# A 16-bit row of column numbers for the one-hots of the ranking stage

## The chip, the cores and the metric

The kernel runs on one core of a Trainium2 chip. The metric is the device time of one execution in microseconds (us), and a comparison goes by the median of several executions. TensorE is PE in the profile (PEld is its weight load), VectorE is DVE, ScalarE is ACT, GpSimd is POOL and SyncE is SP.

## What is computed

The input is a graph of 50,000 nodes with 128 features each and 12,500 edges, given as two lists of node numbers, `src` and `dst`. Four graph layers follow one another, each behind a layer norm and added to what it read:

```python
h = jnp.maximum(_layernorm(x, axis=-1), 0.0)
x = x + _L0_gnn_ref(h, edge_index, edge_attr_32, ...)   # three attention layers over the edges
h = jnp.maximum(_layernorm(x, axis=-1), 0.0)
x = x + _L1_gnn_ref(h, edge_index, L1_gnn_weight, L1_gnn_bias)
h = jnp.maximum(_layernorm(x, axis=-1), 0.0)
x = x + _L2_gnn_ref(h, src, dst, edge_weight)           # three hops of weighted sums
h = jnp.maximum(_layernorm(x, axis=-1), 0.0)
x = x + _L3_gnn_ref(h, edge_index, L3_gnn_W, L3_gnn_b, L3_gnn_W_dict, L3_gnn_b_dict)
```

For the sums over edges the kernel sorts the edges itself. The stage at hand counts how many edges each node has and, for each edge, how many edges before it have the same key. It does that once for `src` and once for `dst`.

## The kernel before

`build` runs the stages one behind the other: `constants`, `ranks`, `node_table`, `dense_first`, then the stages over the edges, then `dense_last`. Between two stages all engines meet at a barrier, so what a stage gains moves all that follows forward.

**The row of numbers.** `constants` lets GpSimd write the numbers 0 to 511 as 32-bit integers in every one of 128 partitions (line 126), and VectorE casts them into `K.iota` (line 147), which line 2085 allocates as 32-bit floats. Nothing but lines 278 and 280 reads `K.iota`.

**The ranking stage.** `ranks` takes the 12,500 edges in 100 tiles of 125 edges, one edge to a partition. A node number is split into a high part (0 to 97) and a low part of 9 bits (0 to 511). For each tile and each of the two keys:

- VectorE shifts a row of node numbers to get the high parts (`pbi`, line 272), and makes two one-hots by comparing `K.iota` with a number that each partition holds for itself: `ohp`, 98 columns, for the high part (line 278) and `ohc`, 512 columns, for the low part (line 280). The result is bf16, the per-partition number is a 32-bit float.
- GpSimd makes the transposed one-hot `ohpt` from `pbi` (line 322).
- TensorE multiplies `ohpt` with the counts so far, `K.cnt` (line 225, two passes in 32 bits, result `look`), and adds the tile's one-hots to the counts in PSUM (line 227). ScalarE copies the new counts to `K.cnt` (line 239).
- VectorE adds up, one tile later, the matches within the tile (line 288) and the looked-up counts that `ohc` selects (line 294). Each of the two has an accumulator read behind it.

The order on VectorE is written out by hand: the three instructions of `src`, those of `dst`, then the two sums of the tile before for `src` and for `dst`. All tiles that engines pass to one another have two buffers, and `look` has two for each key. The first four tiles are written out, the other 96 run in a hardware loop of 24 turns with four tiles each. In the loop, VectorE's queue also computes the addresses and the numbers that its semaphores are compared with.

Of the kernel before, what the change touches and what calls it, by code (L numbers as in the profile page):

```python
# [12 lines left out]

F32, I32, BF16 = mybir.dt.float32, mybir.dt.int32, mybir.dt.bfloat16
ALU, ACT = mybir.AluOpType, mybir.ActivationFunctionType
D = 128
P = 125
# [4 lines left out]
LO = 512  # L22
# [303 lines left out]
def node_table(nc, K):  # L326

    with phase(nc, "table", ["s_tot", "s_carry", "s_tab", "s_out"]) as (block, s):
        info = s.sb("info", [K.NP, LO, 4])
        scan = s.sb("scan", [K.NP, 2, LO])  # L330
        pc = s.ps("pc", [K.NP, 2])

        @block.vector
        def _(v):
            for n, k in enumerate(("src", "dst")):
                nc.vector.tensor_copy(info[:, :, n], K.cnt[k][:])
                nc.vector.tensor_tensor_scan(scan[:, n, :], K.cnt[k][:], K.cnt[k][:], 0.0, ALU.add, ALU.bypass)
            nc.vector.drain().then_inc(s.s_tot, 1)
            v.wait_ge(s.s_carry, 1)
            for n in range(2):  # L340
                nc.vector.tensor_scalar(info[:, :, 2 + n], scan[:, n, :], pc[:, n:n + 1], None, ALU.add)
            nc.vector.drain().then_inc(s.s_tab, 1)

        @block.tensor
        def _(pe):
            pe.wait_ge(s.s_tot, 1)
            for n in range(2):
                last = nc.tensor.matmul(pc[:, n:n + 1], K.carry[0:K.NP, 0:K.NP], scan[:, n, LO - 1:LO], start=True, stop=True)
            last.then_inc(s.s_carry, 1)

        @block.sync
        def _(sp):
            sp.wait_ge(s.s_tab, 1)
            hold(sp, s)
            sp.dma_start(K.info.rearrange("(p c) w -> p c w", c=LO), info[:]).then_inc(s.s_out, 16)
            sp.wait_ge(s.s_out, 16)
# [108 lines left out]
def spread_back(nc, K, at, x):  # L465

    with phase(nc, at, []) as (block, s):
        @block.vector
        def _(v):
            E = K.E  # L470

            nc.vector.scalar_tensor_tensor(out=x[:], in0=K.nlast[:], scalar=-1.0, in1=x[:], op0=ALU.add, op1=ALU.mult)
            v.drain()
            nc.vector.tensor_tensor_scan(x[:, E - 1::-1], K.nlast[:, E - 1::-1], x[:, E - 1::-1], 0.0,
                                         ALU.mult, ALU.subtract)
# [347 lines left out]
def start_form(nc, K, at, bounds):  # L823

    with phase(nc, at, []) as (block, s):
        @block.vector
        def _(v):
            if bounds:
                nc.vector.tensor_scalar(K.nstart[:], K.nstart[:], 2 * BIG, -BIG, ALU.mult, ALU.add)
            else:  # L830
                nc.vector.tensor_scalar(K.nstart[:], K.nstart[:], 0.0, None, ALU.is_gt)
# [1226 lines left out]
def build(nc, a, out):  # L2058
    K = Box()
    K.N, K.E = a["x"].shape[0], a["src"].shape[0]  # L2060
    K.NT, K.NCH = K.E // P, K.E // CH
    K.NI = K.NCH // SLOTS
    assert K.E == K.NI * SLOTS * CH and K.NT <= D
    K.NP = -(-K.N // LO)
    K.x, K.out = a["x"], out
    dram = lambda name, shape: nc.dram_tensor(name, shape, F32, kind="Internal").ap()
    K.info = dram("node_info", (K.NP * LO, 4))
    K.recd, K.recj = dram("records_d", (K.E, REC)), dram("records_j", (K.E, 4))
    K.tab = [dram(f"gat_out{l}", (K.E + 1, D)) for l in range(3)]
    K.tabu, K.taba = dram("gcn_sum", (K.E + 1, D)), dram("hops_sum", (K.E + 1, D))  # L2070
    K.tabe = [dram(f"hop{n}", (K.E + 1, D)) for n in range(2)]
    K.xs, K.xd, K.vs, K.vd, K.h2 = (dram(n, (K.E, D)) for n in ("x_src", "x_dst", "self_src", "self_dst", "h2_dst"))
    K.rows = dram("node_rows", (K.N, ROW))
    with ExitStack() as ctx:
        sb = lambda c, n, shape, dt=F32: c.enter_context(nc.sbuf_tensor("k_" + n, shape, dt))
        K.wl, K.wr, K.we = sb(ctx, "wl", [D, 3, D]), sb(ctx, "wr", [D, 3, D]), sb(ctx, "we", [32, 3, D])
        K.att, K.bcol = sb(ctx, "att", [D, 3, D]), sb(ctx, "bcol", [D, 3])
        K.w1, K.w3, K.wd = sb(ctx, "w1", [D, D]), sb(ctx, "w3", [D, HEADS, D]), sb(ctx, "wd", [D, HEADS])
        K.b1row, K.bdrow, K.eps = sb(ctx, "b1row", [D, D]), sb(ctx, "bdrow", [D, HEADS]), sb(ctx, "eps", [D, 1])
        K.b3s = sb(ctx, "b3s", [3, HEADS + 2, D], BF16)  # L2080
        K.ident, K.identb = sb(ctx, "ident", [D, D]), sb(ctx, "identb", [D, D], BF16)
        K.onesb = sb(ctx, "onesb", [D, D], BF16)
        with ExitStack() as c1:
            K.before, K.carry, K.block2 = sb(c1, "before", [D, D]), sb(c1, "carry", [D, D]), sb(c1, "block2", [D, D])
            K.iota, K.part = sb(c1, "iota", [D, LO]), sb(c1, "part", [D, 1])
            K.cnt = {k: sb(c1, f"cnt_{k}", [K.NP, LO]) for k in ("src", "dst")}
            K.col = {k: sb(c1, f"col_{k}", [P, K.NT]) for k in ("src", "dst")}
            K.occ = {k: sb(c1, f"occ_{k}", [P, K.NT]) for k in ("src", "dst")}
            K.wcol = sb(c1, "wcol", [P, K.NT])
            constants(nc, K, a)  # L2090
            ranks(nc, K, a)
            node_table(nc, K)
            dense_first(nc, K, a)
        with ExitStack() as c2:
            K.nstart = sb(c2, "nstart", [D, K.E], BF16)
            with ExitStack() as c3:
                K.nlast = sb(c3, "nlast", [D, K.E], BF16)

                K.hd = K.u = sb(c3, "hd", [D, K.E])
                flags(nc, K, "flags_d", K.recd, (R_NSTART, R_NLAST), (K.nstart, K.nlast), REC)  # L2100
                start_form(nc, K, "bounds", True)
                for l in range(3):
                    gat(nc, K, a, l)
                    spread_back(nc, K, f"spread{l}", K.hd)
                start_form(nc, K, "factors", False)
                gcn_messages(nc, K)
                spread_back(nc, K, "spread_u", K.u)
                gcn_update(nc, K)
                K.nstartj = K.nlast
                flags(nc, K, "flags_j", K.recj, (J_NSTART,), (K.nstartj,), 4)  # L2110
                for n in range(3):
                    hop(nc, K, n)
            gate_messages(nc, K)
        dense_last(nc, K)
# [23 lines left out]
```

## Time and profile before

| | |
|---|---|
| median of 3 runs | 5365.11 us (5354.57 to 5365.77) |
| profiled execution, its own time | 5365.92 us |
| its span on the core | 5363.9 us |
| mean granted TensorE clock, of full speed | 0.739 |
| PE busy | 3283.6 us (61%) |
| DVE busy | 3443.5 us (64%) |
| ACT busy | 2319.2 us (43%) |
| POOL busy | 2293.4 us (43%) |

The shares are means over stages that have different limits. The ranking stage lies between about 62 and 406 us of the span, which is the second half of the first of the 40 slices of the page and all of the second and third.

### The profile page before, as it was taken

How to read it: one execution, taken by the hardware profiler on the slowest of the kernel's cores; microseconds unless marked ns; L12 is line 12 of the kernel's file. 1: busy time of each engine (PE TensorE's matmuls, PEld its weight loads, DVE VectorE, ACT ScalarE, POOL GpSimd, SP SyncE). 2: the span in 40 equal slices, each digit the busy share in tenths (PEclk: the TensorE clock that was granted, in tenths of full speed). 3: DMA queues.
4: the chain of work that ended last, by engine and by line, in shares of the span. 5: the costliest groups of instructions: out<-in, count | busy, mean ns of one | idle time of the engine just before them, and what ended most of it. 6: DMA issues, size and time to landing. Idle time of an engine off the chain costs nothing. (4 is left out here: it accounts for less than half of the span.)

```text
span 5363.9 us, 59937 instructions
## 1 busy us (share of the span) xinstructions
PE 3283.6 (61%) x11618; PEld 1803.2 (34%) x11618; DVE 3443.5 (64%) x11169; ACT 2319.2 (43%) x5207; POOL 2293.4 (43%) x1913
## 2 busy tenths in 40 slices
PE   4777888886466488483222533332332379999998
PEld 1223444444144244242112522222322333333333
DVE  6994555554476677686445644334545458888888
ACT  2334667665477345252542220001332345555554
POOL 3556556531566153351432527777888810000000
PEclk9997777776588699796555655555555589999999
DMA  2002333332233122122765943434333322222221
GB/s 105 0 0 70 98 100 99 99 99 77 61 85 89 41 54 54 36 62 52 178 159 116 239 92 85 77 75 85 77 82 78 76 76 79 79 79 79 76 78 64
DMA packets 662716, 443.44 MB, mean 83 GB/s; under 512 B 280178, under 2 KB 589407, under 8 KB 662115
## 3 DMA queue, kind: packets, MB, share of 16 engines
q1 hardware_dynamic: 388994, 274.17, 18.1%
q0 software_dynamic: 128000, 96.21, 9.5%
q10 hardware_dynamic: 145475, 70.43, 5.0%
q8 instruction: 74, 1.21, 0.1%
q14 instruction: 173, 1.42, 0.1%
HBM read 233.67 MB, written 210.61 MB: 83 GB/s over the span
## 5 line engine op out<-in xcount | busy, mean ns | idle before, releaser
L1950 PE MATMUL last_ps_z<-k_w,last_at 128*128 128x512 f32 x1568 | 749.9, 611 | 0.0
L2044 DVE SCALAR_TENSOR_TENSOR last_res<-last_zc,last_gate,last_res 128x128 f32<-128x128 f32 (+1 forms) x1960 | 558.6, 347 | 42.3 <-issue 1.8
L599 POOL DMA_INDIRECT gat_g<-gat_out,gat_rec x200 | 251.6, 1258 | 404.0 <-DMA gat_rec<-records_d 318.7
L1950 PEld LDWEIGHTS last_ps_z<-k_w,last_at 128*128 128x128 f32 x1568 | 276.4, 191 | 321.7 <-issue 321.7
L599 POOL DMA_INDIRECT gat_g<-in_x,gat_rec x200 | 259.1, 1296 | 285.1 <-DMA gat_rec<-records_d 188.0
L2005 ACT ACTIVATE last_zc<-last_ps_z 128x768 f32<-128x768 f32 x392 | 319.8, 816 | 65.1 <-PE last_ps_z L1950 45.7
L1213 POOL DMA_INDIRECT hop_g<-hop,hop_rec x200 | 251.4, 1257 | 90.4 <-issue 57.6
L1326 POOL DMA_INDIRECT node_rows<-gate_row,gate_rec x200 | 250.9, 1254 | 61.0 <-issue 60.4
L1338 POOL DMA_INDIRECT gate_g<-hops_sum,gate_rec x200 | 243.5, 1218 | 77.2 <-issue 60.0
L1530 POOL DMA_INDIRECT first_recinf<-node_info,first_recidx x200 | 242.4, 1212 | 76.8 <-issue 60.6
L1360 PE MATMUL gate_ps_m<-k_ident,gate_msg 125*128 125x125 f32 x100 | 27.4, 429 | 384.4 <-DVEq L1454 384.4
L2008 ACT ACTIVATE last_zg<-last_ps_z,last_gate 128x128 f32<-128x128 f32 (+1 forms) x784 | 249.6, 383 | 0.7 <-DVE last_gate L2033 0.7
L1947 PE MATMUL last_ps_z<-k_b3s,k_onesb 3*128 3x512 bf16 (+1 forms) x784 | 215.9, 377 | 46.7 <-ACT last_zg L2008 46.7
L1227 ACT COPY hop_orow<-hop_ps_o 125x512 f32<-125x512 f32 x75 | 44.0, 586 | 462.4 <-PE hop_ps_o L1246 462.4
L1831 DVE SCALAR_TENSOR_TENSOR first_row<-first_h,first_ps_y 128x512 f32<-128x512 f32 x98 | 67.4, 688 | 260.5 <-ACTq L1760 260.5
L888 POOL DMA_INDIRECT msg_g<-gat_out,msg_rec x100 | 122.5, 1225 | 248.6 <-DMA msg_rec<-records_d 180.5
L1681 PE MATMUL first_ps_xa<-first_x,k_ident 128*128 128x512 f32 x196 | 150.3, 860 | 116.2 <-ACTq L1752 106.0
L1538 POOL DMA_INDIRECT records_d<-first_rec,first_recpos x100 | 118.9, 1189 | 235.5 <-DVEq L1631 208.0
L1078 POOL DMA_INDIRECT upd_g<-gcn_sum,upd_rec x100 | 127.4, 1274 | 192.4 <-DMA upd_rec<-records_d 142.1
L322 POOL TENSOR_SCALAR rank_ohpt_src<-rank_pbi_src,k_part 98x125 f32<-98x125 int32 x100 | 117.4, 1174 | 209.3 <-DVE rank_pbi_src L272 180.5
L1688 PE MATMUL first_ps_y<-first_x,k_ident 128*128 128x512 f32 x196 | 179.4, 1016 | 41.9 <-DVE first_row L1831 41.6
L1996 ACT ACTIVATE last_gate<-last_gate 128x32 f32<-128x32 f32 x98 | 22.6, 230 | 389.3 <-DVE last_gate L2023 389.2
(335 smaller groups left out, 9169.9 us busy)
## 6 DMA issues: line engine op xcount, KB each, us to landing
node_rows<-first_row SPq DMA_DIRECT2D x97, 528.0 KB
last_row<-node_rows SPq DMA_DIRECT2D x97, 528.0 KB
first_x<-in_x SPq DMA_DIRECT2D x97, 256.0 KB
out<-last_res SPq DMA_DIRECT2D x97, 256.0 KB
gat_out<-gat_orow SPq DMA_DIRECT2D x75, 224.0 KB
hop<-hop_orow ACTq DMA_DIRECT2D x50, 224.0 KB
gat_rec<-records_d SPq DMA_DIRECT2D x75, 84.0 KB
rank_keyb_src<-in_src SPq DMA_DIRECT2D x1, 6250.0 KB, 18.2
```

What stands on the lines that cost most here:

```text
L599: nc.gpsimd.indirect_dma_start(g[w][:, k * T + t, :], None, src[:, :], bass.IndirectOffsetOnAxis(ap=rec[w][:].bitcast(I32)[:, t, word:word ...
L1213: nc.gpsimd.indirect_dma_start(g[u][:, t, :], None, source[:, :], bass.IndirectOffsetOnAxis(ap=rec[u][:].bitcast(I32)[:, t, word:word + 1] ...
L1326: nc.gpsimd.indirect_dma_start(K.rows[:, :], bass.IndirectOffsetOnAxis(ap=rec[w][:].bitcast(I32)[:, t, word:word + 1], axis=0), row[w][:, ...
L1338: nc.gpsimd.indirect_dma_start(g[w][:, k * T + t, :], None, K.taba[:, :], bass.IndirectOffsetOnAxis(ap=rec[w][:].bitcast(I32)[:, t, word:w ...
L1530: nc.gpsimd.indirect_dma_start(R.inf[r % 2][:, n, t, :], None, K.info[:, :], bass.IndirectOffsetOnAxis(ap=R.idx[:, n, r * KR + t:r * KR + ...
L1681: nc.tensor.matmul(F.xa[c % 2][0:q], K.ident[0:q, 0:q], F.x[c % XSLOTS][0:q], start=True, stop=False)
L1688: nc.tensor.matmul(F.y[c % 2][0:q], K.ident[0:q, 0:q], F.x[c % XSLOTS][0:q], start=True, stop=False)
L1947: return nc.tensor.matmul(ps_z[b][0:q, hs, :], K.onesb[0:3, 0:q], K.b3s[:, hs, :], start=start, stop=not start)
L1950: return nc.tensor.matmul(ps_z[b][0:q, hs, :], at_[c % 2][:, t, 0:q], K.w3[:, hs, :], start=start, stop=not start)
L2005: nc.scalar.activation(zc[c % 2][0:q, t], ps_z[j % ZB][0:q, 0:CHAIN, :], ACT.Relu).then_inc(s.s_relu, 1)
L2008: nc.scalar.activation(zg[c % 2][0:q, k, t, :], ps_z[j % ZB][0:q, CHAIN + k, :], ACT.Relu, scale=gate[c % 3][0:q, t, CHAIN + k:CHAIN + k + ...
L2044: nc.vector.scalar_tensor_tensor(out=res[w][0:q, t, :], in0=zc[c % 2][0:q, t, k, :], scalar=gate[c % 3][0:q, t, k:k + 1], in1=before, op0= ...
```

## The change

The tile `K.iota` is allocated as 16-bit integers. The cast of line 147 then writes 16-bit integers, and lines 278 and 280 read them. The number each partition compares with stays a 32-bit float, and the one-hots stay bf16. The tile takes 1,024 bytes a partition in place of 2,048.

```diff
-F32, I32, BF16 = mybir.dt.float32, mybir.dt.int32, mybir.dt.bfloat16
+F32, I32, BF16, I16 = mybir.dt.float32, mybir.dt.int32, mybir.dt.bfloat16, mybir.dt.int16
...
             K.before, K.carry, K.block2 = sb(c1, "before", [D, D]), sb(c1, "carry", [D, D]), sb(c1, "block2", [D, D])
-            K.iota, K.part = sb(c1, "iota", [D, LO]), sb(c1, "part", [D, 1])
+            K.iota, K.part = sb(c1, "iota", [D, LO], I16), sb(c1, "part", [D, 1])
```

## Rows read from the trace of the kernel before

**Rows 1.** The page: busy times, then tenths of 40 slices (VectorE, granted clock).

```profile
PE 3283.6 (61%) x11618; PEld 1803.2 (34%) x11618; DVE 3443.5 (64%) x11169; ACT 2319.2 (43%) x5207; POOL 2293.4 (43%) x1913
...
DVE  6994555554476677686445644334545458888888
...
PEclk9997777776588699796555655555555589999999
```

**Rows 2.** Windows: length, busy us of each engine, granted clock, DMA share, GB/s.

```profile
62.00:406.00 344.00, 261.86 (x600) 100.34 (x600) 333.65 (x1401) 117.23 (x200) 183.56 (x200) 0.94 0.00 0
146.00:174.00 28.00, 22.84 (x51) 8.63 (x50) 27.43 (x117) 9.93 (x17) 14.59 (x16) 0.88 0.00 0
188.00:285.00 97.00, 68.84 (x172) 25.94 (x170) 95.64 (x404) 33.99 (x58) 52.02 (x57) 1.00 0.00 0
286.00:293.00 7.00, 7.00 (x11) 2.86 (x11) 6.59 (x29) 1.68 (x3) 3.76 (x4) 0.54 0.00 0
293.00:300.00 7.00, 5.20 (x14) 1.78 (x12) 6.27 (x27) 3.01 (x6) 2.87 (x3) 1.00 0.00 0
```

**Rows 3.** Groups by form, VectorE, 62 to 406 us (busy us, mean ns, idle).

```profile
L294 DVE SCALAR_TENSOR_TENSOR rank_junk_dst<-rank_ps_look_dst,rank_ohc_dst 125x512 f32<-125x512 f32 x100 | 68.0, 680 | 3.4 <-PE rank_ps_look_dst L225 2.8
...
L280 DVE TENSOR_SCALAR rank_ohc_dst<-k_iota,rank_colc_dst 125x512 bf16<-125x512 f32 x100 | 48.8, 488 | 0.0
L280 DVE TENSOR_SCALAR rank_ohc_src<-k_iota,rank_colc_src 125x512 bf16<-125x512 f32 x100 | 48.2, 482 | 0.0
...
L278 DVE TENSOR_SCALAR rank_ohp_dst<-k_iota,rank_colp_dst 125x98 bf16<-125x98 f32 x100 | 31.9, 319 | 1.3
L278 DVE TENSOR_SCALAR rank_ohp_src<-k_iota,rank_colp_src 125x98 bf16<-125x98 f32 x100 | 26.6, 266 | 4.9 <-PE rank_ps_count_src L227 2.5 <-issue 0.2
```

**Rows 4.** Timeline (start us, us, what), VectorE, one tile of the hardware loop.

```profile
202.56 0.21 DVE L272 TENSOR_SCALAR rank_pbi_src<-rank_keyb_src 98x125 int32 x1
...
202.88 0.48 DVE L280 TENSOR_SCALAR rank_ohc_src<-k_iota,rank_colc_src 125x512 bf16<-125x512 f32 x1
...
205.21 0.68 DVE L294 SCALAR_TENSOR_TENSOR rank_junk_dst<-rank_ps_look_dst,rank_ohc_dst 125x512 f32<-125x512 f32 x1
...
205.82 0.21 DVE L272 TENSOR_SCALAR rank_pbi_src<-rank_keyb_src 98x125 int32 x1
```

**Rows 5.** Timeline, the same tile on GpSimd and TensorE.

```profile
202.98 1.30 POOL L322 TENSOR_SCALAR rank_ohpt_src<-rank_pbi_src,k_part 98x125 f32<-98x125 int32 x1 [1.74 <-PE rank_ps_count_dst L227]
...
204.26 0.60 POOL L322 TENSOR_SCALAR rank_ohpt_dst<-rank_pbi_dst,k_part 98x125 f32<-98x125 int32 x1
...
204.61 1.12 PE L225 MATMUL rank_ps_look_src<-k_cnt_src,rank_ohpt_src 98*125 98x512 f32 x2 [1.79 <-DVE rank_junk_src L288]
...
205.78 1.02 PE L225 MATMUL rank_ps_look_dst<-k_cnt_dst,rank_ohpt_dst 98*125 98x512 f32 x2
```

**Rows 6.** Timeline, the first tile of a turn of the loop, VectorE.

```profile
198.85 0.21 DVE L272 TENSOR_SCALAR rank_pbi_src<-rank_keyb_src 98x125 int32 x1
199.21 0.29 DVE L278 TENSOR_SCALAR rank_ohp_src<-k_iota,rank_colp_src 125x98 bf16<-125x98 f32 x1
...
199.84 0.30 DVE L272 TENSOR_SCALAR rank_pbi_dst<-rank_keyb_dst 98x125 int32 x1
200.19 0.27 DVE L278 TENSOR_SCALAR rank_ohp_dst<-k_iota,rank_colp_dst 125x98 bf16<-125x98 f32 x1
```

**Rows 7.** Groups by form, VectorE, a later stage: 16-bit tensors in and out.

```profile
L831 DVE TENSOR_SCALAR k_nstart<-k_nstart 128x12500 bf16<-128x12500 bf16 x1 | 3.4, 3417 | 0.7 <-PEq L56 0.7
```

**Rows 8.** Timeline, TensorE in the stretch at the low clock.

```profile
290.12 1.91 PE L225 MATMUL rank_ps_look_src<-k_cnt_src,rank_ohpt_src 98*125 98x512 f32 x2
...
292.25 1.13 PE L225 MATMUL rank_ps_look_dst<-k_cnt_dst,rank_ohpt_dst 98*125 98x512 f32 x2
```

**Rows 9.** Timeline, VectorE in the stage of the constants.

```profile
3.36 0.42 DVE L147 CAST k_iota<-const_iota_i 128x512 f32<-128x512 int32 x1
...
14.51 0.68 DVE L153 TENSOR_SCALAR k_att<-k_block,const_att_c 128x128 f32<-128x128 f32 x3 [10.54 <-DMA const_b<-in_L_gnn_b]
```

## The prediction

> **What bounds the kernel now.** I read the page first, for the place of the stage. of its 40 slices of 134 us, VectorE shows a 9 in two alone, the second and third, and these lie wholly in the ranking stage; its 64% over the span is a mean that says nothing of this stage [rows 1]. The windows then give the stage by itself: between 62 and 406 us, VectorE is busy for 333.65 of 344 us (97%), TensorE for 261.86, GpSimd for 183.56 and ScalarE for 117.23, and in the undisturbed stretch from 188 to 285 us VectorE has 95.64 of 97 [rows 2]. DMA is at 0.00 there, so no transfer limits anything. A busy share alone doesn't prove a bound, so I looked at one tile. Successive tiles start on VectorE 3.26 us apart (202.56 and 205.82), and its instructions follow one another without a gap [rows 4]. The other engines sit idle in each tile: GpSimd works 1.30 + 0.60 = 1.90 us of the 3.26 [rows 5]. TensorE takes 205.78 − 204.61 = 1.17 us for a key [rows 5], so 2.34 us for a tile. The stage goes at VectorE's pace.
>
> The waits that the rows name have to be read with the code. TensorE's multiplication at 204.61 is put down to line 288 on VectorE, but the code makes it wait for GpSimd's `ohpt_src` of the same tile, which ended at 202.98 + 1.30 = 204.28, some 0.33 us before [rows 5]. So the chain of a tile is `pbi_src` on VectorE (202.56), `ohpt_src` on GpSimd from 0.42 us later, the multiplications of both keys, and at its end VectorE's sums one tile later. `look_dst` is done at 205.78 + 1.02 = 206.80 [rows 5]. VectorE reaches the sum that reads it 205.21 − 202.56 = 2.65 us behind the start of the next tile [rows 4], at 205.82 + 2.65 = 208.47. The chain has 1.67 us in hand.
>
> **The change, part by part.** What changes on this path is the price of lines 278 and 280, 400 instructions in all. I work it out from two slopes.
>
> Today 512 columns cost 482 ns and 98 columns 266 ns on `src` [rows 3]: (482 − 266) / (512 − 98) = 0.522 ns a column, and 482 − 512 × 0.522 = 215 ns that every instruction costs whatever its width. A VectorE instruction of the same kind, a comparison with a number, whose tensors are 16 bits on both sides is in the trace: 12,500 columns in 3,417 ns [rows 7]. Less the same 215 ns that is 0.256 ns a column, half of today's. The nearest row for the new form is this one, though it is bf16 in, not a 16-bit integer, and its number is part of the instruction, not one for each partition; the row of today, 0.522, is the other end. I take 0.256, as what the two rows differ in is the width of the input, and that is what the change alters. Then `ohc` falls by 512 × 0.266 = 136 ns to 346, `ohp` by 98 × 0.266 = 26 ns to 240, a key by 162 ns and a tile by 324 ns.
>
> The Trainium skill bears on this choice: in "Vector Engine (DVE) Microarchitecture Reference", section 5.1, four elements a cycle need every source and destination of an instruction with one input tensor to be two bytes wide and in SBUF, and two 4-byte elements can pass at best. By it 512 columns would save 512 / 0.96 × (1/2 − 1/4) = 133 ns, by an estimate from the page's clock, and a tile 0.32 us as well.
>
> Of the 100 tiles, 24 open a turn of the loop and look different. There `pbi_src` starts at 198.85 and the next tile at 202.56, 3.71 us in place of 3.26 [rows 4, 6]. `ohp_dst` starts at 200.19, after `pbi_dst` has ended at 199.84 + 0.30 = 200.14, so here VectorE waits, for its queue's address work or for GpSimd, and what is saved ahead of that point can vanish in the wait; what lies behind it (the `dst` pair) can't. So I count 0.162 us for these, with 0 and 0.324 as bounds. The first two tiles of the stage are prepared before TensorE has given anything and their saving is lost in VectorE's first waits: 0. That leaves 74 ordinary tiles.
>
> - 74 × 0.324 = 24.0 us
> - 24 × 0.162 = 3.9 us (0 to 7.8)
>
> **GpSimd** shares something with VectorE: `ohpt_src` takes 1.30 us while VectorE makes its one-hots, `ohpt_dst`, of the same size, 0.60 us while it sums [rows 5], and `ohp_dst` takes 319 ns where `ohp_src` takes 266 [rows 3]. The 0.70 us that GpSimd loses should shrink with VectorE's instructions, which brings the chain forward. For VectorE the price can go either way: it gets back 319 − 266 = 53 ns in each tile (5 us) if the two miss each other, and loses more if they meet more often. The tile that opens a turn shows the latter, with `pbi_dst` at 0.30 in place of 0.21 and `ohp_src` at 0.29 in place of 0.27 [rows 3, 4, 6]: 0.11 us × 76 = 8 us. I take 0. The page "GPSIMD Engine Reference" of the Trainium skill, section "Key points", speaks against the change here: GpSimd contends with VectorE instructions in a mode that uses two ports, and the faster mode is still one. By it the contention stays, for a shorter time; rows 5 agree that there is one, and the sum has it between −5 and +8.
>
> **What is late next.** A tile would take 3.26 − 0.32 = 2.94 us. TensorE needs 2.34, GpSimd at most 1.90, so VectorE stays the bound at the full clock. The chain's reserve falls: VectorE reaches the sum 0.32 us earlier in its tile and the tile itself comes 0.32 us earlier, so 1.67 − 0.65 = 1.02 us are left, and more if GpSimd gets faster. That matters where the granted clock drops to half. There TensorE takes 292.25 − 290.12 = 2.13 us a key, 4.26 us a tile [rows 8], more than VectorE. In the worst stretch, with the clock at 0.54 and 1.00 behind it, VectorE is busy for 6.59 + 6.27 of 14 us, where the undisturbed one would give 13.80: 0.9 us lost today [rows 2]. In the stretch of short drops, clock 0.88, it is 27.43 of 28 and loses almost nothing [rows 2]. The stage has 344 × (1 − 0.94) / 0.5 = 41 us at the low clock [rows 2]. In these, TensorE would be short of VectorE's new pace by 41 × (1 − 2.94 / 4.26) = 13 us, against 41 × (1 − 3.26 / 4.26) = 10 us before, and catches up at the full clock as long as the reserve lasts. I charge 3 us, with 0 (nothing but the old waits) and 10 (the reserve gone in most drops) as bounds.
>
> **What costs nothing.** The cast of line 147 takes 0.42 us; were its 16-bit output no faster or slower, VectorE still waits 10.54 us for a load before line 153 [rows 9]. Without that cover the cast could cost some 0.3 us. The 1,024 bytes that come free move other tiles; no row shows that a place in SBUF matters, and I count 0. TensorE reads the same bf16 one-hots. Later stages only start earlier.
>
> The sum: 24.0 + 3.9 − 3 = 24.9 us. Against the profiled execution's own 5365.9 us that gives **5341 us**; this execution lies 0.8 us above the median of the runs, 5365.1, so by the median it would be 5340, and I keep 5341. Its own range is 5329 (24.0 + 7.8 + 5 = 36.8 saved) to 5352 (half of the losses at once: 24.0 + 3.9 − 10 − 4 = 13.9 saved).
>
> **The rivals.**
> - *No faster form.* The integer input, or the 32-bit number for each partition, keeps the instruction at 0.522 ns a column. For it: the only 16-bit row lacks both [rows 7]. Against it: nothing in the rows ties the rate of an instruction to its per-partition number. Lines 278 and 280 keep their 266 and 482 ns and the time is 5366, within its spread.
> - *The saving is given back on TensorE and GpSimd.* All the losses come together, 24.0 + 0 − 10 − 8 = 6 us saved, 5360, or half way, 5355. Against it: 1.02 us of reserve, and the long stretches at clock 1.00 [rows 2].
> - *Slower: the integer input takes the instruction to a slower form.* Line 294 shows one: 680 ns for 512 columns, with a second tensor [rows 3]. `ohc` would rise by 680 − 482 = 198 ns and `ohp` by 198 × 98 / 512 = 38, a tile by 0.47 us, 100 tiles by 47 us: 5413. It decides from any rate above 0.522 ns a column, as nothing on VectorE hides it. Against it: the 32-bit integer shift of line 272, 0.21 us for 125 columns [rows 4], is no slower than its width asks for, so integers as such aren't penalised.
>
> **How the numbers follow.** Forecast 0.76, no faster form 0.11, given back 0.08, slower 0.05. The measurement can tell about 0.2% (10.7 us) from no change, so faster means under 5354. The forecast lies there nearly whole (0.75), and of the case that gives back some (0.03) falls there: faster 0.78. Same: 0.11 + 0.05 + 0.01 = 0.17. Slower 0.05. The range goes from 5329, the forecast's lower end, to 5358, which takes in the forecast and most of what is given back, some 0.82; the two cases at 5366 and 5413 are left out.
>
> **What would show it.** Right: lines 280 and 278 at about 346 and 240 ns; tiles 2.94 us apart, turns of four about 1.1 us shorter; VectorE still over 95% busy; `ohpt_src` under 1.30 us. Wrong: 482 ns unchanged; or 346 ns but tiles still over 3.1 us apart, with VectorE waiting for `look` or `count`; or `pbi_dst` and `ohp_dst` longer than now; or a mean clock in the stage well below 0.94, since a change of the clock by itself would move the result by more than my 3 us.

## The result, and the profile after

The first timing gave 5325.0 us median for the changed kernel (six runs, 5322.35 to 5338.0) beside 5365.44 us for the kernel before (six runs, 5354.57 to 5374.47): a ratio of 0.9931, 95% interval 0.9915 to 0.9947, which is 40 us less with an interval of 28 to 46. Two further occasions gave 5343.49 beside 5375.64 us (0.9942, 0.9930 to 0.9955) and 5327.0 beside 5359.33 us (0.9942, 0.9928 to 0.9955): 32.2 and 32.3 us less. The forecast was 5341 us with a range of 5329 to 5358, so 25 us less. The direction was right; the gain was larger than forecast on every occasion, and the first time lay below the range.

The profiled execution took 5338.0 us, with a span of 5335.9. Its page, the rows that answer to [rows 1]:

```profile
PE 3273.7 (61%) x11618; PEld 1801.7 (34%) x11618; DVE 3409.6 (64%) x11169; ACT 2319.4 (43%) x5207; POOL 2267.1 (42%) x1913
...
DVE  5985555554567687686445644434545458888888
...
PEclk9997877875677698795555655555555589999999
```

VectorE has lost 34 us of busy time, GpSimd 26. In the ranking stage (window from 61 us to the stage's end: length, then busy us of PE, PEld, DVE, ACT and POOL, granted clock, DMA share, GB/s), answering to the first of [rows 2]:

```profile
61.00:375.00 314.00, 249.22 (x600) 95.19 (x600) 301.04 (x1402) 117.22 (x200) 150.41 (x200) 0.98 0.00 0
```

VectorE still is busy for 301.04 of 314 us (96%). The clock is at 0.98 here, where it was at 0.94. The groups by form in the same window, answering to [rows 3], with GpSimd's row beside them:

```profile
L322 POOL TENSOR_SCALAR rank_ohpt_src<-rank_pbi_src,k_part 98x125 f32<-98x125 int32 x100 | 88.4, 884 | 208.9 <-DVE rank_pbi_src L272 191.8 <-PE rank_ps_count_dst L227 13.9 <-PE rank_ps_count_src L227 3.2
...
L280 DVE TENSOR_SCALAR rank_ohc_dst<-k_iota,rank_colc_dst 125x512 bf16<-125x512 int16 x100 | 36.0, 360 | 0.0
L280 DVE TENSOR_SCALAR rank_ohc_src<-k_iota,rank_colc_src 125x512 bf16<-125x512 int16 x100 | 34.9, 349 | 0.0
...
L278 DVE TENSOR_SCALAR rank_ohp_dst<-k_iota,rank_colp_dst 125x98 bf16<-125x98 int16 x100 | 28.3, 283 | 5.0 <-PE rank_ps_count_dst L227 5.0
L278 DVE TENSOR_SCALAR rank_ohp_src<-k_iota,rank_colp_src 125x98 bf16<-125x98 int16 x100 | 24.6, 246 | 3.9 <-PE rank_ps_count_src L227 1.3
```

The 512 columns take 349 ns on `src` in place of 482, the 98 columns 246 in place of 266. GpSimd's `ohpt_src`, which nothing in the change touches, takes 884 ns on the mean of all tiles; in the ordinary tile below it is 0.96 us. The timeline of one ordinary tile (start us, duration us, what), answering to [rows 4, 5]:

```profile
205.03 0.22 DVE L272 TENSOR_SCALAR rank_pbi_src<-rank_keyb_src 98x125 int32 x1
...
205.44 0.96 POOL L322 TENSOR_SCALAR rank_ohpt_src<-rank_pbi_src,k_part 98x125 f32<-98x125 int32 x1 [1.38 <-DVE rank_pbi_src L272]
...
206.38 0.61 POOL L322 TENSOR_SCALAR rank_ohpt_dst<-rank_pbi_dst,k_part 98x125 f32<-98x125 int32 x1
...
207.33 0.68 DVE L294 SCALAR_TENSOR_TENSOR rank_junk_dst<-rank_ps_look_dst,rank_ohc_dst 125x512 f32<-125x512 f32 x1
...
207.91 1.02 PE L225 MATMUL rank_ps_look_dst<-k_cnt_dst,rank_ohpt_dst 98*125 98x512 f32 x2
...
207.94 0.21 DVE L272 TENSOR_SCALAR rank_pbi_src<-rank_keyb_src 98x125 int32 x1
...
208.77 0.38 PE L227 MATMUL rank_ps_count_dst<-rank_ohc_dst,rank_ohp_dst 125*98 125x512 bf16 x1
```

Tiles are 207.94 − 205.03 = 2.91 us apart, where they were 3.26. GpSimd's `ohpt_src` takes 0.96 us in place of 1.30, so `look_dst` is done at 207.91 + 1.02 = 208.93, 3.90 us behind the tile's start and not 4.24. VectorE reaches its sum at 207.94 + (207.33 − 205.03) = 210.24: the reserve is 1.31 us. And the tile that opens a turn of the loop, answering to [rows 6]:

```profile
198.22 0.38 PE L227 MATMUL rank_ps_count_src<-rank_ohc_src,rank_ohp_src 125*98 125x512 bf16 x1
...
198.47 0.22 DVE L272 TENSOR_SCALAR rank_pbi_src<-rank_keyb_src 98x125 int32 x1
...
198.83 0.27 DVE L278 TENSOR_SCALAR rank_ohp_src<-k_iota,rank_colp_src 125x98 bf16<-125x98 int16 x1
...
199.30 0.38 PE L227 MATMUL rank_ps_count_dst<-rank_ohc_dst,rank_ohp_dst 125*98 125x512 bf16 x1
199.31 0.30 DVE L272 TENSOR_SCALAR rank_pbi_dst<-rank_keyb_dst 98x125 int32 x1
...
199.81 0.25 DVE L278 TENSOR_SCALAR rank_ohp_dst<-k_iota,rank_colp_dst 125x98 bf16<-125x98 int16 x1 [0.20 <-PE rank_ps_count_dst L227]
```

The next `pbi_src` starts at 202.12, so it takes 3.65 us. In the trace before, TensorE's counts around the same place were

```profile
198.60 0.38 PE L227 MATMUL rank_ps_count_src<-rank_ohc_src,rank_ohp_src 125*98 125x512 bf16 x1
...
199.68 0.38 PE L227 MATMUL rank_ps_count_dst<-rank_ohc_dst,rank_ohp_dst 125*98 125x512 bf16 x1
```

These rows hold what I had missed. Before the change, `ohp_src` starts at 199.21, 0.23 us after `count_src` of the tile before has ended (198.98), and `ohp_dst` at 200.19, 0.13 us after `count_dst` has (200.06). After it, `ohp_src` starts at 198.83, 0.23 us after 198.60, and `ohp_dst` at 199.81, 0.13 us after 199.68. The cause stands in line 275: it waits for `c * T + max(t, 1)` counts. Here c is the turn, T the tiles in a turn (4) and t the tile's place in it. In tiles with t of 1 to 3 this is the count of two tiles back, which the two buffers need. In the loop's first tile, t = 0, it is one more: the count of the tile just before, which can only be made after that tile's whole chain. The `max` acts in the first tile of all, which has none before it, and the same line serves the loop, where it asks for one count too many. GpSimd waits in the same way in line 318.

Stage by stage, from the moments at which the stages begin on VectorE, the first traces differ by −31.6 us up to the end of the ranking stage (379.35 to 347.71 us from 27 us on), and by +3.6 us in all that follows, in pieces of both signs (+3.4 in one of the stages over the edges, −3.7 in the last), where the instructions are the same. Such pieces come and go whatever the kernel: the last stage takes 1034.1 us in the traces of the kernel before and of e1 below, and 1029.5 in those of e2, e5 and e11; from the start of `gcn_update` to that of the hops it is 277.9 us in the kernel before and 287.8 in e3.

### The profile page after: what moved, and what is told of

It reads as the page before. It is cut to its first block and busy times, and to the rows that moved or that the text cites. A ratio compares the mean times of both kernels' runs of the same rounds, so it can differ in the third digit from the quotient of the medians.

```text
span 5335.9 us, 59937 instructions
## 1 busy us (share of the span) xinstructions
PE 3273.7 (61%) x11618; PEld 1801.7 (34%) x11618; DVE 3409.6 (64%) x11169; ACT 2319.4 (43%) x5207; POOL 2267.1 (42%) x1913
## 5 line engine op out<-in xcount | busy, mean ns | idle before, releaser
L1691 PEld LDWEIGHTS first_ps_y<-k_w,first_ht 128*128 128x128 f32 (+1 forms) x784 | 155.0, 274 | 86.1 <-issue 86.1
## 6 DMA issues: line engine op xcount, KB each, us to landing
rank_keyb_src<-in_src SPq DMA_DIRECT2D x1, 6250.0 KB, 18.3
```

## The experiments

Each kernel was run against the kernel before on the same chip. The stage's length is from the first instruction of line 272 to the end of line 309 (310 or so where lines were added). "Ordinary" and "opening" are the distances from the start of `pbi_src` in such a tile to the next, as most tiles of the kind show them at the full clock; a low clock makes single ones longer, up to 4.8 us. e6, e7 and e8 were executed once each, so only their traces are read.

| kernel | ordinary, us | opening, us | stage, us | clock | ratio to before (95%) |
|---|---|---|---|---|---|
| before | 3.25 | 3.71 to 3.83 | 344.5 | 0.94 | |
| after | 2.91 | 3.55 to 3.65 | 312.7 | 0.98 | 0.9931 (0.9915 to 0.9947) |
| e1, after again | 2.91 | 3.55 to 3.65 | 311.1 | 0.99 | 0.9942 (0.9930 to 0.9955) |
| e11, after a third time | 2.91 | 3.64 | 314.7 | 0.96 | 0.9942 (0.9928 to 0.9955) |
| e2, after, old tile size | 2.91 | 3.55 to 3.65 | 311.5 | 0.99 | 0.9948 (0.9934 to 0.9961) |
| e3, 32-bit integers | 3.25 | 3.71 to 3.82 | 342.0 | 0.97 | 1.0001 (0.9991 to 1.0010) |
| e7, 16 bits for line 280 alone | 2.98 | 3.66 to 3.76 | 318.5 | 0.95 | one run |
| e4, turns of ten | 2.91 | 3.56 to 3.67 | 301.5 | 0.99 | 0.9906 (0.9892 to 0.9921) |
| e8, GpSimd makes one more | 2.92 | 4.51 | 342.2 | 0.97 | one run |
| e6, line 278 wide and slow | 3.20 | 4.30 | 373.4 | 0.85 | one run |
| e5, exact wait, 16 bits | 2.91 | 2.91 | 294.4 | 1.00 | 0.9896 (0.9874 to 0.9918) |
| e9, exact wait, 32-bit floats | 3.25 | 3.25 | 327.7 | 1.00 | 0.9972 (0.9961 to 0.9984) |
| e10, exact wait, turns of ten | 2.91 | 2.91 | 294.7 | 1.00 | 0.9917 (0.9902 to 0.9932) |

**e1 and e11: the changed kernel again.** No edit.

> The changed kernel once more, timed against the kernel before on another occasion. If the gain is what the ranking stage shows in the two traces (379.35 - 347.71 = 31.6 us), the median gain over five rounds is 29 to 34 us. If something outside the stage gains too, as the first medians of 5365.4 and 5325.0 suggest, it is 38 to 42 us. By my forecast it would have been 25.

> The changed kernel a third time against the kernel before, on the same occasion as e9. Stage gain as before, 31 to 32 us; I expect a median gain of 28 to 36 us, and the first occasion's 40 us as the spread of the medians. If the gain comes out at 38 us or more again, something outside the ranking stage gains too.

Measured: 32.2 and 32.3 us. Their stages are 33.4 (e1) and 29.8 us (e11) shorter than in the one trace of the kernel before, and 30.9 and 27.3 us shorter than in e3, which has the old distance of 3.25 us again. In e11 the clock was lowest of the four traces with the 16-bit row and the old wait (after, e1, e2, e11), and its stage is 3.6 us longer than that of e1. First e1, then e11:

```profile
61.00:373.00 312.00, 244.87 (x600) 93.22 (x600) 300.35 (x1402) 117.23 (x200) 150.89 (x200) 0.99 0.00 0
```

```profile
61.00:376.00 315.00, 252.24 (x600) 96.18 (x600) 300.81 (x1401) 117.22 (x200) 149.70 (x200) 0.96 0.00 0
```

What follows: the gain is the ranking stage's, within the few us by which the traces of one kernel differ. The 8 us by which the first medians went beyond it did not come back in either repetition, and its interval (28 to 46 us) holds 32. What made the difference on that occasion is not known; the stages that nothing touched differ by as much from trace to trace, and the one trace of that occasion is of its slowest execution, 5338.0 us.

**e2: does the place in SBUF matter?**

```diff
-            K.iota, K.part = sb(c1, "iota", [D, LO], I16), sb(c1, "part", [D, 1])
+            K.iota, K.part = sb(c1, "iota", [D, 2 * LO], I16)[:, 0:LO], sb(c1, "part", [D, 1])
```

> The change with the 16-bit row in the first half of a tile as large as before, so that no other tile moves in SBUF. If places in SBUF matter, the gain differs from that of e1 by several us, and falls to about 31.6; if they don't, the two agree within 4 us, and lines 278 and 280 take 240 to 250 and 345 to 360 ns as in the changed kernel.

Measured: 5345.87 us beside 5343.49 of e1, and the same stage within 0.4 us. Lines 278 and 280 take the same 246, 283, 349 and 356 ns as in e1, within 1 ns. Places don't matter within 4 us.

**e3: the width, or the integer?**

```diff
-            K.iota, K.part = sb(c1, "iota", [D, LO]), sb(c1, "part", [D, 1])
+            K.iota, K.part = sb(c1, "iota", [D, LO], I32), sb(c1, "part", [D, 1])
```

> The kernel before with the row as 32-bit integers in place of 32-bit floats. If the width makes the gain, as I reckon, lines 278 and 280 stay at 266 and 482 ns and the time within 5 us of the kernel before. If being an integer matters, the instructions change by over 10 ns, up or down. Its trace also gives a second look at the ranking stage at the old pace: at its mean clock (0.94 in the first) and its length (379.35 us with the loads ahead of it).

```profile
L280 DVE TENSOR_SCALAR rank_ohc_src<-k_iota,rank_colc_src 125x512 bf16<-125x512 int32 x100 | 48.2, 482 | 0.0
...
L278 DVE TENSOR_SCALAR rank_ohp_src<-k_iota,rank_colp_src 125x98 bf16<-125x98 int32 x100 | 26.7, 267 | 4.2 <-PE rank_ps_count_src L227 1.5
```

482 and 267 ns, as with floats, and the whole kernel at 1.0001 of the kernel before. So a 32-bit integer input costs and brings nothing beside a 32-bit float one, and what is left for the gain is the width. A 16-bit float row was not run. This trace is also a second one at the old pace, at another clock:

```profile
61.00:404.00 343.00, 252.12 (x600) 96.45 (x600) 333.43 (x1402) 117.23 (x200) 183.87 (x200) 0.97 0.00 0
```

**e7: the two lines apart.**

```diff
             K.iota, K.part = sb(c1, "iota", [D, LO], I16), sb(c1, "part", [D, 1])
+            K.iotaf = sb(c1, "iotaf", [D, D])
...
+            nc.vector.tensor_copy(K.iotaf[:], iota_i[:, 0:D])
...
-                nc.vector.tensor_scalar(ohp[k, b][:], K.iota[0:P, 0:K.NP], colp[k][:, bass.ds(n, 1)], None,
+                nc.vector.tensor_scalar(ohp[k, b][:], K.iotaf[0:P, 0:K.NP], colp[k][:, bass.ds(n, 1)], None,
```

> Line 280 (512 columns) reads the 16-bit row, line 278 (98 columns) a 32-bit float one. By my terms line 280 brings 2 x 0.136 and line 278 2 x 0.026 of a tile's 0.324 us: line 278 is back at 266 ns, tiles are 2.96 to 2.98 us apart in place of 2.91, and the stage is some 5 us longer than in e1 (311.05 us). If the contention with GpSimd decides what line 278 costs, it stays at or above 283 ns on dst whatever its input.

```profile
L281 DVE TENSOR_SCALAR rank_ohc_src<-k_iota,rank_colc_src 125x512 bf16<-125x512 int16 x100 | 35.0, 350 | 0.1
...
L279 DVE TENSOR_SCALAR rank_ohp_dst<-k_iotaf,rank_colp_dst 125x98 bf16<-125x98 f32 x100 | 31.7, 317 | 4.5 <-PE rank_ps_count_dst L228 4.5
L279 DVE TENSOR_SCALAR rank_ohp_src<-k_iotaf,rank_colp_src 125x98 bf16<-125x98 f32 x100 | 26.6, 266 | 3.8 <-PE rank_ps_count_src L228 1.6
```

Ordinary tiles are 2.98 us apart: line 280 brings 3.25 − 2.98 = 0.27 us a tile (forecast 0.272) and line 278 the other 0.07 (forecast 0.052). Line 278 brings more than its width: in the ordinary tiles alone, without the opening ones that the rows above average in, it falls by 332 − 291 = 41 ns on `dst` and by 261 − 239 = 22 on `src`, so the part of `dst` that is spent against GpSimd shrinks too. The stage is 7.5 us longer than in e1, of which 100 × 0.07 are the tiles.

**e4: is it the turns?** The same function with ten tiles in a turn:

```diff
     KEYS = ("src", "dst")
+    T, NCH = 10, K.NT // 10
...
-            for c in peeled(v, K.NCH):
+            for c in peeled(v, NCH):
```

and so for the other three engines.

> The changed kernel with ten tiles in a turn of the loop of the ranking stage in place of four: ten written out and 9 turns, in place of four and 24. A tile that opens a turn takes 3.65 us where the others take 2.91, so 15 fewer of them should save 15 x 0.74 = 11 us, with the other tiles unchanged. If the 0.74 us is not the turn's but comes from waits for other engines that recur anyway, less than 4 us is saved.

Measured: the stage falls from 311.1 (e1) to 301.5 us, 9.6 us, and the kernel by 14.6 us at the medians. Of the 9 tiles that open a turn, eight keep 3.56 to 3.67 us and one has 3.88. I had expected 11 us. So the price goes with the opening of a turn, but this doesn't yet say why.

**e5, e9, e10: the wait.** In both places where it stands, on VectorE and on GpSimd:

```diff
-                v.wait_ge(s.by_name[f"counted_{k}"], c * T + max(t, 1))
+                v.wait_ge(s.by_name[f"counted_{k}"], c * T + (t if again(c) else max(t, 1)))
```

> The changed kernel; in the tile that opens a turn of the loop, VectorE and GpSimd wait for the count of two tiles back, as in the other tiles, in place of that of the tile just before. I had put the late ohp_dst of that tile down to address work on VectorE's queue or to GpSimd. If it is this wait (0.20 us of idle time before line 278 in 24 tiles, and GpSimd's late start behind it), the opening tile falls from 3.65 us to 3.2 to 3.4 us and the kernel gains 6 to 10 us on the changed one. If it is the queue's address work, the opening tile stays within 0.1 us of 3.6 and the gain is under 3 us.

> The kernel before (32-bit float row) with the wait of e5. If the wait for the count of the tile just before is all that sets the opening tiles apart, every tile of the loop is 3.25 us after the one before it and the kernel gains 24 x 0.46 = 11 us on the kernel before, and up to 5 us more because short drops of the clock no longer reach VectorE: 11 to 16 us. The 16-bit row is then worth 100 x (3.25 - 2.915) = 33 us between this kernel and e5. If the wait gives less here than in e5 (16.7 us of the stage), the chain was less late at the slower pace, which is what I reckon: an opening tile was 0.46 us too long before and 0.74 us after the change.

> e5 with ten tiles in a turn of the loop in place of four. If the jump back by itself costs VectorE nothing, the stage is as long as in e5 (294.4 us) within 1 us. If the turn had a price of its own that e5 merely hides, or a longer loop fetches code late, it differs by 2 us or more.

The windows of the stage in e5, e9 and e10:

```profile
61.00:356.00 295.00, 242.95 (x600) 92.25 (x600) 292.29 (x1402) 117.23 (x200) 154.52 (x200) 1.00 0.00 0
```

```profile
61.00:389.00 328.00, 243.58 (x600) 92.74 (x600) 325.52 (x1401) 117.02 (x200) 188.47 (x200) 1.00 0.00 0
```

```profile
61.00:356.00 295.00, 243.97 (x600) 92.72 (x600) 292.11 (x1401) 117.23 (x200) 154.72 (x200) 1.00 0.00 0
```

All 96 tiles of the loop now follow one another at the ordinary distance, 2.91 us in e5 and e10 and 3.25 us in e9. A tile that opens a turn in e5:

```profile
190.41 0.21 DVE L272 TENSOR_SCALAR rank_pbi_src<-rank_keyb_src 98x125 int32 x1
190.54 0.24 DVE L278 TENSOR_SCALAR rank_ohp_src<-k_iota,rank_colp_src 125x98 bf16<-125x98 int16 x1
...
191.09 0.29 DVE L278 TENSOR_SCALAR rank_ohp_dst<-k_iota,rank_colp_dst 125x98 bf16<-125x98 int16 x1
191.23 0.38 PE L227 MATMUL rank_ps_count_dst<-rank_ohc_dst,rank_ohp_dst 125*98 125x512 bf16 x1
...
193.32 0.22 DVE L272 TENSOR_SCALAR rank_pbi_src<-rank_keyb_src 98x125 int32 x1
```

`ohp_dst` starts 0.68 us behind `pbi_src`, where it was 199.81 − 198.47 = 1.34 us, and before `count_dst` of the tile in front has ended (191.61). The two waits make some 0.58 us of the 0.74 us by which an opening tile of the changed kernel was longer. Most of the rest is `ohc_dst`, 0.46 us beside GpSimd's `ohpt_dst` in place of 0.34, and that went with the waits too. So e5 brought more than I expected. VectorE's wait and GpSimd's were changed together and not tried apart; that VectorE stood still for its own is shown by the rows, as `ohp_src` and `ohp_dst` started at the same 0.23 and 0.13 us behind the two counts at both paces.

The stage falls by 311.1 − 294.4 = 16.7 us at the new pace (2.91 us a tile), about double what I expected of e5, and by 344.5 − 327.7 = 16.8 us at the old one (3.25 us), just beyond the upper end of what I expected of e9. In e9, 24 × 0.46 = 11 us are the opening tiles and the rest what low clocks had cost; in e5, 24 × 0.70 = 16.8 are the opening tiles. So the late chain was the smaller part at the old pace, as I had reckoned, and the low clocks made it up. How much they add differs from trace to trace: the stage of e9 is 14.3 us shorter than that of e3, and the stage of e5 is 18.3 and 20.3 us shorter than those of the first trace after and of e11. e10, with 15 turns fewer, differs from e5 by 0.3 us: the jump back and its address work cost the stage nothing that shows.

With the wait gone, the rows of the two inputs can be compared without any disturbance. 16 bits (e5):

```profile
L280 DVE TENSOR_SCALAR rank_ohc_src<-k_iota,rank_colc_src 125x512 bf16<-125x512 int16 x100 | 34.1, 341 | 0.0
...
L278 DVE TENSOR_SCALAR rank_ohp_dst<-k_iota,rank_colp_dst 125x98 bf16<-125x98 int16 x100 | 29.2, 292 | 0.0
L278 DVE TENSOR_SCALAR rank_ohp_src<-k_iota,rank_colp_src 125x98 bf16<-125x98 int16 x100 | 24.0, 240 | 0.0
```

32-bit floats (e9):

```profile
L280 DVE TENSOR_SCALAR rank_ohc_src<-k_iota,rank_colc_src 125x512 bf16<-125x512 f32 x100 | 47.5, 475 | 0.0
...
L278 DVE TENSOR_SCALAR rank_ohp_dst<-k_iota,rank_colp_dst 125x98 bf16<-125x98 f32 x100 | 33.2, 332 | 0.0
...
L278 DVE TENSOR_SCALAR rank_ohp_src<-k_iota,rank_colp_src 125x98 bf16<-125x98 f32 x100 | 26.1, 261 | 0.0
```

512 columns cost 341 and 475 ns, 98 columns 240 and 261 on `src`: (341 − 240) / 414 = 0.244 ns a column against 0.517. Between these two kernels the 16-bit row is worth 327.7 − 294.4 = 33.3 us, beside 100 × (3.25 − 2.915) = 33.5.

**e8: how much reserve, and what does GpSimd's presence cost?**

```diff
+        spare = {"src": s.sb("spare_src", [K.NP, P])}
...
+                        if k == "src":
+                            nc.gpsimd.tensor_scalar(spare[k][:], pbi[k, b][:], K.part[0:K.NP, :], None, ALU.is_equal)
+                            gp.drain()
                         nc.gpsimd.tensor_scalar(ohpt[k, b][:], pbi[k, b][:], K.part[0:K.NP, :], None,
```

> The changed kernel; GpSimd makes the one-hot of src twice, first into a tile of its own, so its part of the chain is about 1.0 to 1.3 us longer and it works 2.5 to 3 of the 2.91 us. The chain's reserve in the changed trace is 1.31 us. If VectorE is the bound with that reserve in hand, ordinary tiles stay 2.9 to 3.0 us apart, and only the opening tiles, which wait for the chain, get about 1 us longer (24 us in all). If GpSimd's contention costs VectorE time of its own, VectorE's instructions under the added work get longer by 50 ns and more and every tile is over 3.0 us. If the chain is already next, tiles go to 3.2 us and more.

```profile
L324 POOL TENSOR_SCALAR rank_spare_src<-rank_pbi_src,k_part 98x125 f32<-98x125 int32 x100 | 89.0, 890 | 165.0 <-DVE rank_pbi_src L273 135.9 <-PE rank_ps_count_src L228 28.6 <-issue 0.5
...
L326 POOL TENSOR_SCALAR rank_ohpt_src<-rank_pbi_src,k_part 98x125 f32<-98x125 int32 x100 | 60.5, 605 | 16.6 <-issue 16.6
...
L279 DVE TENSOR_SCALAR rank_ohp_src<-k_iota,rank_colp_src 125x98 bf16<-125x98 int16 x100 | 24.3, 243 | 21.7 <-PE rank_ps_count_src L228 21.7
```

The first reading held. Ordinary tiles stay 2.92 us apart although the chain is longer (`look_dst` ends 4.67 us behind the tile's start, not 3.91), and the opening ones go from 3.65 to 4.51 us, by 0.86. Six tiles of the others took 4.2 us, and the clock around each of them was at 0.76. With 50% more instructions on GpSimd, line 280 stays at 350 and 360 ns and line 278 at 243 and 291; line 288 on `src` gets 23 ns longer (364 against 341), and that doesn't show in the distance of the tiles. The idle time ahead of `ohp_src`, 21.7 us, is put down to `count_src`, which is line 275's wait.

**e6: the old amount of work with the new input.**

```diff
-                nc.vector.tensor_scalar(ohp[k, b][:], K.iota[0:P, 0:K.NP], colp[k][:, bass.ds(n, 1)], None,
+                nc.vector.tensor_scalar(ohp[k, b][:], K.iotaf[0:P, 0:372], colp[k][:, bass.ds(n, 1)], None,
```

`K.iotaf` holds 0 to 371 as 32-bit floats, and TensorE reads `ohp[k, t % 2][:, 0:K.NP]`.

> The changed kernel with line 280 in its 16-bit form, but line 278 on 32-bit floats and 372 columns wide (TensorE reads the first 98), so that VectorE's work of a tile is again what it was before. If the low clock of the stage (0.94 and 0.97 of full in the two traces at the old pace, 0.98 to 0.99 in those at the new one) goes with the pace, the stage's mean clock is 0.94 to 0.97 again and it is 342 to 346 us long. If it is chance or goes with something else, the clock is 0.98 or more and the length 339 to 341 us, the undisturbed pace alone.

```profile
L323 POOL TENSOR_SCALAR rank_ohpt_src<-rank_pbi_src,k_part 98x125 f32<-98x125 int32 x100 | 150.8, 1508 | 206.5 <-DVE rank_pbi_src L273 157.2 <-PE rank_ps_count_src L228 45.3 <-PE rank_ps_count_dst L228 4.0
...
L279 DVE TENSOR_SCALAR rank_ohp_src<-k_iotaf,rank_colp_src 125x372 bf16<-125x372 f32 x100 | 40.5, 405 | 18.4 <-PE rank_ps_count_src L228 18.4
```

```profile
61.00:435.00 374.00, 293.31 (x600) 112.62 (x600) 333.58 (x1402) 117.06 (x200) 215.18 (x200) 0.85 0.00 0
```

It isn't the clean test that I wanted. The wide line came between GpSimd and its tile: `ohpt_src` went to 1508 ns, so the chain got longer and the opening tiles went to 4.30 us, and the stage to 373.4 us, well outside both expectations. The low clock came back more than fully, at 0.85. But e9 says that the pace alone doesn't bring it: there tiles are as slow as before, 3.25 us, and the clock is at 1.00.

## Why the prediction was right or wrong

The mechanism was right: 16 bits in, half the time a column, and a stage that follows VectorE. The step that failed is the term for the clock, "I charge 3 us", which turned out a gain of 2 to 3 us on the mean of the traces. With it, and the small terms below, the stage gained 31 us and not 25. The first medians gained 40.4 us, more than the 36.8 us of the forecast's own best case, and the cause of those last 8 us stays open.

**The bound: right.** VectorE sets the pace of ordinary tiles, e8 shows that the chain had at least the 4.67 − 3.91 = 0.76 us in hand by which it was made longer (1.31 by the rows), and e7 and e3 show that a tile follows lines 278 and 280 one for one. The reading of the waits (the multiplication waits for `ohpt_src`, not for line 288) held too: `ohpt_src` became 0.34 us shorter and `look_dst` ended 0.34 us earlier in its tile.

**The price of the new form: right.** 0.256 ns a column and 324 ns a tile forecast; 0.244 and 335 to 340 ns measured. The row of the later stage [rows 7] was the right one to take, though it had neither an integer input nor a number for each partition. The rule that I cited of the Trainium skill ("Vector Engine (DVE) Microarchitecture Reference", section 5.1) would have given 0.32 us a tile as well; these traces agree with it, for a 16-bit integer input too (0.335 to 0.34 us). 74 + 24 tiles gave 27.9 us; the typical turn fell from 13.47 to 12.30 or 12.39 us, so 24 turns by 26 to 28.

**The opening tiles: right in size, wrong in cause.** I named "its queue's address work" or GpSimd. e10 shows that the address work plays no part, and e5 that what set these tiles apart was the wait for the count of the tile just before: on VectorE line 275, with GpSimd's own in line 318 changed along with it. What GpSimd added, the slower `ohc_dst`, went with that wait. The size came out near by luck, because half of a tile's saving was a middle: opening tiles fell from 3.71 to 3.65 or 3.55 us, 0.06 to 0.16 against 0.16 forecast. The mistake had a price elsewhere: these tiles have no reserve at all, and my account of the clock spoke of 1.02 us for every tile.

**GpSimd: near the nought that I took.** The Trainium skill has GpSimd contend with VectorE instructions in a mode that uses two ports ("GPSIMD Engine Reference", section "Key points"), and these traces agree. `ohpt_src` went from 1.30 to 0.96 us. Beside the 0.60 us of `ohpt_dst`, which runs beside VectorE's sums, its loss went from 0.70 to 0.36. VectorE's loss on `ohp_dst` went from 332 − 261 = 71 ns to 292 − 240 = 52 ns (e9, e5), so `dst` brought some 19 ns a tile more than its width.

**The clock: the term that failed.** "I charge 3 us" for a reserve that falls. The turns' excess over the undisturbed 13.47 us was 4.7 us in the trace before and 3.2 in e3; over the undisturbed 12.34 us it was 1.4, 0.2, 0.4 and 3.9 us in the four traces after (after, e1, e2, e11). So that term was a gain of 2 to 3 us on the mean, not a loss of 3. The low clock was rarer (0.94 and 0.97 before, 0.96 to 0.99 after), and GpSimd's shorter part left 0.29 us more of the reserve than I had worked out; which of the two did it was not tried. It is a mean of two traces against four, and e11's 3.9 lies above e3's 3.2, so a single execution can still lose by it. The sum without the charge, 27.9 us, with 2.5 us for the clock and some 0.3 us for the first two tiles of the stage, whose saving I had at nought (together 6.49 and 6.63 us before, 6.22 to 6.32 after), is 30 to 31 us: near what the stage and the two later occasions show.

**The range.** Its lower end, 5329, was the forecast's best case, 36.8 us, taken from one execution, with nothing for the spread of the medians. The kernel before alone ran from 5354.57 to 5365.77 us in the three runs known then. 32.2 and 32.3 us below 5365 would have been 5333, inside; the first occasion's 5325 wasn't. No term of the sum accounts for the 8 us between them.

Of the rivals, "no faster form" and "slower" fell with lines 278 and 280. "Given back" fell with the stage's length. What I said would show a step right came about: 346 and 240 ns forecast, 349 and 246 measured; 2.94 us a tile forecast, 2.91 measured; 95% busy, 96% measured; turns 1.1 us shorter, 1.08 to 1.17 measured.

## What to carry to other kernels

Where a one-input VectorE instruction sets the pace and its output is 16 bits, look whether its input can be 16 bits as well: the integers 0 to 511 can, and 512 columns cost 341 ns in place of 475. When one tile in each turn of a loop is longer than the others, work out which tile's signal each of its waits asks for before blaming the loop; here `max(t, 1)`, meant for the first tile of all, cost 16.7 us in 24 turns, half as much as the change brought. The kernel with both, e5, took 0.9896 of the time before (0.9874 to 0.9918), the lowest ratio of all, though the intervals of e4 and e10 overlap with it.

## What the runs showed that I had not expected

The granted TensorE clock of the stage was at 1.00 in all three traces with the exact wait (e5, e9, e10), and below it in all the others, from 0.99 down to 0.85. Neither the pace nor TensorE's busy share orders them: in e9, at the old pace, TensorE is busy for 243.58 of 328 us (74%), in e5 for 242.95 of 295 (82%), both at 1.00, while the kernel before at full clock has 68.84 of 97 us (71%, [rows 2]), and its clock falls all the same. What the three have in common is that TensorE's work comes at an even distance. Its idle time ahead of a tile's first multiplication is typically 0.50 us in e5 and e10 and 0.84 in e9, in every tile of a turn; in the others it is longer once in a turn, about 1.8 us in the kernel before ([rows 5] have 1.79) and 1.5 in the changed one. Whether that decides the clock wasn't tried, and with one trace for each kernel it stays an observation; the traces of the changed kernel alone run from 0.96 to 0.99.

In ordinary tiles GpSimd's instruction over 98 by 125 numbers took 0.60 us beside VectorE's sums, 0.96 beside its one-hots with 16-bit input, 1.30 beside those with 32-bit input and 1.74 beside e6's wide ones (1.51 on the mean of all its tiles). So a VectorE instruction that gets faster can take its neighbour on GpSimd along, here by 0.34 us in each tile.
